# All target tiles of the adjacency build on ScalarE, LayerNorm statistics in two parts, and one early weight quarter

### What is the reference?

```python
edge_index = jnp.stack([src, dst])                       # 625 nodes of 512 features, 20000 edges
x = x + _L0_gnn_ref(_layernorm(x), edge_index, ...)      # graph convolution, 512 -> 128 -> 512
x = x + _L0_ffn_ref(_layernorm(x)[None], ...)[0]         # small FFN; see below
x = x + _L1_gnn_ref(_layernorm(x), edge_index, ...)      # three graph layers of 512 x 512
x = x + _L1_ffn_ref(_layernorm(x)[None], ...)[0]         # 16 experts, one per token

def _layernorm(x, axis=-1, eps=1e-05):
    m = jnp.mean(x, axis=axis, keepdims=True)
    v = jnp.var(x, axis=axis, keepdims=True)
    return (x - m) / jnp.sqrt(v + eps)

# _L0_ffn_ref: what it adds to its input lies in columns 128 to 160 alone
out = out.at[..., 128:144].add(2.0 * oh_lo)
out = out.at[..., 144:160].add(2.0 * oh_hi)
out = out.at[..., 160].add(carry)

# _L1_ffn_ref: every token is sent to one of 16 experts
h = gelu(xf @ w1 + bb1)      # 512 -> 2048
y = h @ w2 + bb2             # 2048 -> 512
```

### Which lines change?

ScalarE makes all four target tiles of a round (`ACT_D = 4`). ScalarE evicts both halves of the small FFN's output; VectorE meanwhile takes the statistics of columns 162 to 511 of each chunk, and those of columns 0 to 161 once the FFN's result has been added; both parts are aggregated together. The first quarter of expert 2's W2 is loaded into its own place in XT as soon as the last logits have been multiplied, and no longer into the buffer of tile 0 after its use. What had that place (`sel`, `x_row`, `x_rowB`, `y_sb`, `y_sbB`) moves into XT, xn, xs and H, with two new waits for stores to DRAM (of the sums, before ScalarE's b1T copy; of the normed rows, before the copy of `x_row`). One warming matmul is dropped.

```diff
--- before.py
+++ after.py
@@ -45,7 +45,7 @@
 LAST = NC + 2
 SW = NPAD + 2
 DW = NC + 1
-ACT_D = 3
+ACT_D = 4
 
 GE = 160
 GM, GT = 128, GE - 128
@@ -54,6 +54,7 @@
 NF = 5
 RESULT = 100
 FCOLS = 108
+CHANGED = 162
 
 NE, HID = 16, 2048
 MH = HID // 128
@@ -156,6 +157,8 @@
         fT = G[:, 0:N_NODES]
         y3T = H[:, 2 * N_NODES:3 * N_NODES]
 
+        stats2 = H[:, 2000:2000 + NCH * 12].rearrange("p (c s v) -> p c s v", c=NCH, s=2)
+
 
         feat = FB[0:NC, 0:NCH * GT].rearrange("p (c f) -> p c f", c=NCH)
         w3_T = G[:, 1792:1792 + NT * GT].rearrange("p (t n) -> p t n", t=NT)
@@ -183,11 +186,13 @@
         xTB = H[:, 2048:2048 + KD * SB_].rearrange("p (k s) -> p k s", k=KD)
         hT = FB[:, 0:MH * SA].rearrange("p (m s) -> p m s", m=MH)
         hTB = FB[:, MH * SA:MH * ROWS].rearrange("p (m s) -> p m s", m=MH)
-        y_sb = [XT[:, 1024 + b * 256:1280 + b * 256] for b in range(2)]
-        y_sbB = XT[:, 384:512]
-        sel = XT[:, 1792:1792 + NCH * SA].rearrange("p (c s) -> p c s", c=NCH)
-        x_row = XT[:, 0:256]
-        x_rowB = XT[0:2 * SB_, 512:768]
+        y_sb = [xs[:, NCH - 1, b * 256:(b + 1) * 256] for b in range(2)]
+        y_sbB = H[:, 2176:2304]
+        sel = XT[:, 2048:2048 + NCH * SA].rearrange("p (c s) -> p c s", c=NCH)
+        x_row = xn[:, NCH - 1, 0:256]
+        x_rowB = xn[0:2 * SB_, NCH - 1, 256:512]
+
+        w2_two = XT[:, 0:HID].rearrange("p (m n) -> p m n", m=4)
 
 
         maps = C[:, :, :].rearrange("p c n -> p (c n)")[:, HID:NCH * NPAD]
@@ -233,6 +238,7 @@
         s_edges, s_x, s_wconv, s_blin, s_cols = (sem(n) for n in ("edges_in", "x_in", "wconv_in", "blin_in", "cols_in"))
         s_wlin, s_ffnw, s_win, s_gw, s_bg2 = (sem(n) for n in ("wlin_in", "ffnw_in", "win_in", "gnnw_in", "bg2_in"))
         s_w1 = [[sem(f"w1_in{b}_{j}") for j in range(2)] for b in range(2)]
+        s_w2_two = sem("w2_in_tile2_quarter")
         s_w1_two, s_w2_end, s_w1q = sem("w1_in_tiles2_5"), sem("w2_in_end"), sem("tile0_w1_block_used")
         s_w2 = [[sem(f"w2_in{b}_{h}") for h in range(2)] for b in range(2)]
         s_iota, s_ident, s_rev, s_ones, s_loops, s_winz = (sem(n) for n in
@@ -376,6 +382,8 @@
             first_of_two(1)
             sp.wait_ge(s_ost, 16 * 2 * NCH)
             first_of_two(2)
+            sp.wait_ge(s_lgT, 2)
+            sp.dma_start(w2_two, W2[2, 0:HID // 2, :].rearrange("(p m) n -> p m n", p=128)[:, 0:4, :]).then_inc(s_w2_two, 16)
             sp.wait_ge(s_xst, 16 * 2 * NCH)
             sp.wait_ge(s_xrow, 1)
             first_of_two(3)
@@ -401,7 +409,7 @@
                 else:
                     sp.wait_ge(s_h, 4)
                 sp.dma_start(w1_sb[1][:, k, :], W1[bass.ds(e, 1), j * 256:(j + 1) * 256, :].rearrange("a (p r) n -> p (a r) n", r=2)[:, r, :]).then_inc(s_w1[1][j], 16)
-            for q in range(4):
+            for q in range(1, 4):
                 h, r = q // 2, q % 2
                 sp.wait_ge(s_l2, q + 1)
                 sp.dma_start(w2_sb[0][:, 4 * q:4 * q + 4, :],
@@ -694,8 +702,9 @@
                 nc.scalar.activation(ffn_features(layer, t)[:, a:b], P[:, g % 8, 0:b - a], ACT.Relu,
                                      bias=(bf_c[:, t:t + 1] if layer else 0.0)).then_inc(s_fa, 1)
 
-            act.wait_ge(s_y3, 2)
-            nc.scalar.activation(y3T[:, HALF:N_NODES], P[:, 5, 0:N_NODES - HALF], ACT.Identity, bias=b3_c[:, 0:1]).then_inc(s_y3c, 1)
+            for h, (a, b) in enumerate(HALVES):
+                act.wait_ge(s_y3, h + 1)
+                nc.scalar.activation(y3T[:, a:b], P[:, 4 + h, 0:b - a], ACT.Identity, bias=b3_c[:, 0:1]).then_inc(s_y3c, 1)
             sqrt_var()
             copy_transposed()
 
@@ -715,6 +724,7 @@
 
             nc.scalar.activation(rstd[0:1, 0:1], ones[0:1, 0:1], ACT.Gelu)
             act.sem_inc(s_ycp, 1)
+            act.wait_ge(s_ost, 16 * 2 * NCH)
             act.wait_ge(s_b1T, 1)
             nc.scalar.activation(b1T[:, :, 0:MH].rearrange("p e (q r) -> p e q r", r=8),
                                  P[:, 5, 0:256].rearrange("p (r e q) -> p e q r", r=8, q=2), ACT.Copy)
@@ -964,7 +974,7 @@
             t.then_inc(s_y3, 1)
 
 
-            keep_warm(7, C[0:NC, 0, 0:DIM])
+            keep_warm(6, C[0:NC, 0, 0:DIM])
             ln_no[0] += 1
             transpose_norm()
 
@@ -1181,17 +1191,21 @@
                     slot_tokens()
 
                 def second_a(q):
-                    if q % 2 == 0:
-                        if b or first:
+                    apart = isinstance(p, int) and i == 2
+                    if apart and q == 0:
+                        pe.wait_ge(s_w2_two, 16)
+                    elif q % 2 == 0 or (apart and q == 1):
+                        if b or first or q < 2:
                             pe.wait_ge(s_w2[b][q // 2], 16 * (p + 1))
                         else:
-                            pe.wait_ge(s_w2[0][q // 2], 16 * (p + 2))
+                            pe.wait_ge(s_w2[0][1], 16 * (p + 2))
                     elif end and q == 3:
                         pe.wait_ge(s_w2_end, 16)
                     pe.wait_ge(s_gelu, 4 * i + q + 1)
                     for m in range(4 * q, 4 * q + 4):
                         for g in range(2):
-                            mm = nc.tensor.matmul(P[g * SA:(g + 1) * SA, 7, 0:256], hT[:, m, :], w2_sb[b][:, m, g * 256:(g + 1) * 256],
+                            w2 = w2_two[:, m] if apart and q == 0 else w2_sb[b][:, m]
+                            mm = nc.tensor.matmul(P[g * SA:(g + 1) * SA, 7, 0:256], hT[:, m, :], w2[:, g * 256:(g + 1) * 256],
                                                   start=False, stop=(m == MH - 1))
                     if not more:
                         mm.then_inc(s_l2, 1)
@@ -1324,17 +1338,17 @@
 
             batch_no = [0]
 
-            def norm(chunk_ready=None, batches=ALL_CHUNKS, ahead=0):
+            def norm(chunk_ready=None, batches=ALL_CHUNKS, ahead=0, halves=False):
 
 
                 for first, end in batches:
                     for c in range(first, end):
                         if chunk_ready:
                             chunk_ready(c)
-                        last = nc.vector.bn_stats(stats[0:NC, c, :], xs[0:NC, c, :])
+                        last = nc.vector.bn_stats(stats2[0:NC, c, 0, :] if halves else stats[0:NC, c, :], xs[0:NC, c, 0:CHANGED if halves else DIM])
                     link(last)
                     for c in range(first, end):
-                        last = nc.vector.bn_aggr(mv[0:NC, c, :], stats[0:NC, c, :])
+                        last = nc.vector.bn_aggr(mv[0:NC, c, :], stats2[0:NC, c].rearrange("p s v -> p (s v)") if halves else stats[0:NC, c, :])
                     link(last)
                     ts(rstd[0:NC, first:end], mv[0:NC, first:end, 1], EPS, None, ALU.add).then_inc(s_var, 1)
                     batch_no[0] += 1
@@ -1408,8 +1422,9 @@
 
             ya, ys, ysel = sv(460, NCH, 4), sv(480, NCH, 4), sv(500, NCH, 4)
             res, oh, car = sv(520, NCH, 2), sv(540, NCH * 2, 16), sv(700, NCH)
-            dve.wait_ge(s_y3, 1)
-            ts(y3T[:, 0:HALF], P[:, 4, 0:HALF], b3_c[:, 0:1], None, ALU.add).then_inc(s_y3c, 1)
+            dve.wait_ge(s_xsum, 1)
+            for c in range(NCH):
+                nc.vector.bn_stats(stats2[0:NC, c, 1, :], xs[0:NC, c, CHANGED:DIM])
             dve.wait_ge(s_y3, 3)
             y3 = P[0:NC, 6, 0:2 * CASES * NCH].rearrange("p (c n) -> p c n", c=NCH)
             tt(ya[0:NC], y3[:, :, 0:4], madd[0:NC, :].unsqueeze(2).to_broadcast([NC, NCH, 4]), ALU.mult)
@@ -1425,10 +1440,9 @@
                     res[0:NC].rearrange("p c s -> p (c s)").unsqueeze(2).to_broadcast([NC, NCH * 2, 16]), ALU.is_equal))
             link(tt(oh[0:NC].rearrange("p (c s) n -> p c (s n)", s=2), oh[0:NC].rearrange("p (c s) n -> p c (s n)", s=2),
                     act2[0:NC, :].unsqueeze(2).to_broadcast([NC, NCH, 32]), ALU.mult))
-            dve.wait_ge(s_xsum, 1)
             tt(xs[0:NC, :, 128:160], xs[0:NC, :, 128:160], oh[0:NC].rearrange("p (c s) n -> p c (s n)", s=2), ALU.add)
             link(tt(xs[0:NC, :, 160:161], xs[0:NC, :, 160:161], car[0:NC, :].unsqueeze(2), ALU.add))
-            norm()
+            norm(halves=True)
 
 
             with dve.Fori(0, 3) as l:
@@ -1476,7 +1490,6 @@
                     link(tt(right[:, :, :, 1], level[d][0:NC], here, ALU.mult))
                     link(tt(right[:, :, :, 0], level[d][0:NC], right[:, :, :, 1], ALU.subtract))
             nc.vector.tensor_copy(oh16[0:NC], leaf[0:NC]).then_inc(s_oh, 1)
-            nc.vector.memset(x_rowB, 0.0).then_inc(s_rowB, 1)
 
             cnt16, top, big, cap, jump, extra = (sv(230 + 16 * i, NE) for i in (3, 4, 5, 6, 7, 8))
             cmp, val, le = sv(374, NE, MORE), sv(518, NCH, NE), keys
@@ -1512,8 +1525,10 @@
                 nc.vector.tensor_copy(xT[b].rearrange("p (g j) s -> p j g s", g=2),
                                       P[:, 6, 256:512].rearrange("p (j g s) -> p j g s", j=2, g=2)).then_inc(s_xTc, 1)
 
```

(2 more changed lines are left out.)

### What did one profiled run look like?

How to read it: one execution, slowest core, us unless ns; L and a number is a source line. 1 busy time by engine, 2 the same in 40 slices (tenths; PEclk the granted TensorE clock), 3 DMA queues, 4 the chain that set the end, 5 groups by cost and what they waited for, 6 DMA issues and landing times.

```text
span 568.3 us, 9997 instructions
## 1 busy us (share of the span) xinstructions
PE 527.9 (93%) x3229; PEld 286.3 (50%) x3229; DVE 184.7 (32%) x556; ACT 144.5 (25%) x508; POOL 72.6 (13%) x99
## 2 busy tenths in 40 slices
PE   5889999998999999999999899999999999788884
PEld 3546668454466475445455444445555365334432
DVE  5998998746100201366720111110011101100110
ACT  3467665022011011004202222112222122202211
POOL 4000000090000000000013122112221112112011
PEclk9999999999999999999999899999999999999998
DMA  6149941003020010227899999999999999999980
GB/s 129 15 155 431 427 171 38 1 1 94 0 75 0 1 73 0 76 66 270 306 398 418 412 424 421 422 424 422 426 423 419 419 427 413 416 421 429 422 361 18
DMA packets 26514, 145.85 MB, mean 257 GB/s; under 512 B 10479, under 2 KB 12729, under 8 KB 16882
## 3 DMA queue, kind: packets, MB, share of 16 engines
q1 hardware_dynamic: 23282, 142.92, 62.3%
q0 software_dynamic: 3200, 2.50, 2.1%
HBM read 142.38 MB, written 4.72 MB: 259 GB/s over the span
## 4 chain that ended last, share of the span: by engine, by line
PE 71%; DMA 16%; DVE 6%; issue 3%; ACT 1%; POOL 1%; DVEq 0%; ACTq 0%; SPq 0%; POOLq 0%
PE P L1194 14%; PE P L1108 14%; DMA w<-in_L_ffn_W 13%; PE P L981 9%; PE P L991 7%; PE P L811 6%; PE P L1000 4%; DMA XT<-normed_rows,C 3%; PE P L1159 2%; DVE stats L1334 2%; PE P L812 1%; DVE H L1309 1%; PE P L1172 1%; PE P L837 1%; PE P L894 1%
## 5 line engine op out<-in xcount | busy, mean ns | idle before, releaser
L1194 PE MATMUL P<-w,FB 128*64 128x256 f32 x1024 | 117.0, 385 | 5.0 <-DMA w<-in_L_ffn_W 5.0
L1108 PE MATMUL P<-w,H 128*64 128x512 f32 x448 | 100.2, 595 | 8.8 <-DMA w<-in_L_ffn_W 8.3
L1194 PEld LDWEIGHTS P<-w,FB 128*64 128x64 f32 x1024 | 72.6, 138 | 43.9 <-issue 10.6
L1597 DVE COPY H<-P 128x512 f32<-128x512 f32 x30 | 20.7, 691 | 198.8 <-PE P L1108 198.4
L737 ACT ACTIVATE FB<-P,FB 128x64 f32<-128x64 f32 x256 | 54.4, 360 | 117.4 <-PE P L1159 117.4
L1108 PEld LDWEIGHTS P<-w,H 128*64 128x64 f32 x448 | 32.1, 137 | 68.5 <-issue 57.9
L811 PE MATMUL P<-H 125*126 125x500 bf16 x176 | 56.7, 399 | 4.1 <-DVE H L1309 1.7
L1309 DVE TENSOR_SCALAR H<-iota,small 125x626 bf16<-125x626 f16 x176 | 55.9, 380 | 4.6 <-PE P L812 1.6
L981 PE MATMUL P<-G,XT 128*125 128x512 f32 x120 | 52.0, 592 | 0.0
L636 ACT ACTIVATE H<-G,small 125x126 bf16<-125x126 f16 x132 | 43.9, 391 | 26.6 <-PE P L812 23.7
L991 PE MATMUL P<-C,H 125*128 125x313 f32 (+1 forms) x160 | 42.4, 425 | 0.0
(11 more groups left out here) (313 smaller groups left out, 435.5 us busy)
## 6 DMA issues: line engine op xcount, KB each, us to landing
w<-in_L_ffn_W SPq DMA_DIRECT2D x53, 2048.0 KB, 26.1
w<-in_L_ffn_W SPq DMA_DIRECT2D x14, 1024.0 KB, 9.6
G<-in_L_gnn_W SPq DMA_DIRECT2D x3, 1024.0 KB, 5.6
G<-in_L_ffn_W SPq DMA_DIRECT2D x2, 1024.0 KB, 8.2
C<-in_L_ffn_W SPq DMA_DIRECT2D x2, 1024.0 KB, 10.3
xs<-in_L_ffn_W SPq DMA_DIRECT2D x2, 1024.0 KB, 11.1
xn<-in_L_ffn_W SPq DMA_DIRECT2D x2, 1024.0 KB, 10.7
xs<-in_x SPq DMA_DIRECT2D x1, 1120.0 KB
```

The costliest lines, as they stand in the source:

```text
L1108: mm = nc.tensor.matmul(P[g * SA:(g + 1) * SA, h, :], xT[b][:, k, :], w1a[k][:, h, g], start=(k == 0), stop=(k == KD - 1))
L1194: mm = nc.tensor.matmul(P[g * SA:(g + 1) * SA, 7, 0:256], hT[:, m, :], w2_sb[b][:, m, g * 256:(g + 1) * 256], start=False, stop=(m == MH - 1))
```

### What were the times without the change?

| what | value |
|---|---|
| time | 570.39 us median of 3 runs (569.57 to 571.41) |
| profiled execution | 570.08 us, its span 568.3 us |
| busy share of the span | PE 93%, DVE 32%, ACT 25%, POOL 13% |
| chain that ended last | PE 71%, DMA 16%, DVE 6%, issue 3% |
| longest pieces of that chain | DMA of expert weights, 35.02 us from 472.37 us and 36.66 us from 511.27 us |
| source tiles (L1309, DVE) | x176, mean 380 ns |
| target tiles by ACT (L636) | x132, mean 391 ns |
| DMA | 145.85 MB; between 400 and 430 GB/s in nearly every slice after 284 us |

### What happened to the run time?

Faster: a run takes 0.78% less time than it did.

The changed kernel takes 565.32 us (median of 4 runs, 564.45 to 566.64), the kernel before 569.98 us in the same comparison (569.43 to 571.41). The ratio is 0.9922, 95% interval 0.9897 to 0.9948: 4.66 us by the medians.

What follows compares the result with a forecast made beforehand. The prediction took the expert stage to stay bound by its weight loads, so each gain reaches the end: 4.5 + 1.7 + 2 = 8.2 us, giving 562 us, 80% between 556.5 and 567.5 us.

Steps and rivals of the forecast that it cites:

- Statistics, forecast 1.7 us: After the first FFN: 162 instead of 512 columns on the path, 1.3 us for 3.07 us; gain 1.7 us.
- Early weight quarter, forecast 2 us: Expert stage: 1.05 MB taken out of the saturated stream into an earlier hole; about 2.4 us, counted as 2 us.
- the weight stream is saturated from about 281 us on: Expert stage: weight loads fill the queues from then and carry the end; taking 1.05 MB out gives about 2.4 us.
- Fourth target tile, forecast 4.5 us: Adjacency build: ScalarE makes VectorE's target tile too, saving 0.1 us a round over 44 rounds, 4.5 us.
- a ceiling of 0.21 us: Adjacency build: VectorE's target tile, the most a round can save, 9 us over 44 rounds.
- a loop of signals between the engines: Adjacency build: TensorE starts 0.64 us after the first source tile, ScalarE 0.63 us after TensorE; about 1.27 us a round.
- The way to the other side, 576 us: Adjacency rounds at ScalarE's 1.5 us (+5 us), gathers and tile 1 delayed 2.5 us: 576 us; chance of slower 0.06.

### Why was the prediction right in its direction and too large in its sum?

The measured 565.3 us lie inside the range of 556.5 to 567.5 us, and the kernel became faster, as forecast. But the gain is 4.7 us (ratio 0.9922, 0.9897 to 0.9948) where the sum said 8.2 us.

**Main cause of the measured gain.** It is spread over three parts, of which the shorter statistics path behind the small FFN is the largest: 1.76 us in the traces. With the statistics taken in one part again the kernel took 567.28 us, 1.9 us above the changed kernel by the ratios; with the early W2 quarter undone 566.21 us, 1.4 us above; with the fourth target tile back on VectorE 566.24 us, 0.8 us above. Together that is 4.1 us, against 4.4 us for the whole by the same measure. Each of the three is uncertain by about 1.8 us, so their order rests on the traces. The whole is clear of noise.

**Statistics, forecast 1.7 us: right.** The five statistics behind the FFN's result went from 3.07 to 1.24 us, the aggregation cost 0.05 us more, and the first transpose came 1.76 us sooner after the last addition. The 350 other columns took 2.22 us in a stretch in which VectorE had waited, and ScalarE's second eviction was not delayed.

**Early weight quarter, forecast 2 us: right in kind, too large.** The megabyte did go into the hole in the traffic ahead of the expert stage, whole: soon after the end of tile 0 the weight stream was 1.05 MB ahead of the kernel before. The step that was mis-sized is "the weight stream is saturated from about 281 us on". It is not so in the first tiles of the changed kernel: the load queue waits 4.5 us for tile 1's second layer, as it did before, and now that a megabyte less is waiting in the queues they begin to run dry at 303 us. Half of the lead is gone 18 us later, and 0.5 MB at 0.42 MB/us is 1.2 us.

**Fourth target tile, forecast 4.5 us: the step that failed.** The forecast took 0.1 us a round for all 44 rounds, from a ceiling of 0.21 us and from a loop of signals between the engines that it put at 1.27 us, and it put nothing for what stands between and behind the blocks. The term measured 0.8 us by the times, with an uncertainty of 1.8 us, and 1.2 to 1.8 us in the traces where the small FFN starts. What it had wrong:

- The steady round fell from 1.385 to 1.31 us, by 0.075 us. That this is near 1.27 us is partly luck: the 1.27 us added VectorE's way to TensorE to TensorE's way to ScalarE, which is no closed circle, and did not ask what fills these ways. The chain of waits does run round a circle of pairs and tiles. With the rounds written out as constants, with the same tiles, ring and signals, the circle is gone from the chain, and a round takes 1.16 us. So 0.15 us of the 1.31 us is the queues' own control. It sits at the loop's end: within a round the tiles came 0.295 us apart, across its end 0.38 to 0.47 us. Without loops the tile that left VectorE was worth 0.17 us a round (1.33 against 1.16 us), with them 0.075 us: taking the loops away saved only 0.05 us a round while that tile was there, so most of the control had been hidden beside it. In sum the rounds became 2.3 to 2.9 us shorter.
- ScalarE, busy without a gap, came later to the copies of a finished block, and the pauses between the blocks grew by 0.7 us (by 1.6 us in the changed kernel's own profile, where the clock fell).
- Behind the build 0.36 us more was lost in VectorE's idle time. Its cause stays open.

**The way to the other side, 576 us: did not come.** ScalarE lost its slack, but a round took 1.31 us and not 1.5 us. The gather of tile 1's rows landed in 6.52 us against 6.80 us. That of tile 3's rows took 11.62 us against 10.34 us, and TensorE took them up 1.0 us later after the third aggregation's start than before; the queues moved 425 GB/s in the six microseconds that followed, against 420 before.

**A part of the profiled difference is chance.** The profiled execution of the changed kernel ran its warming matmuls ahead of the second block at a granted clock of 0.50 and started that block 0.75 us later than the kernel before; its span of 564.9 us is from the slowest of its four runs. Two other profiled kernels with the same code up to that point, one with the statistics in one part and one without the early quarter, kept 1.00 there, and their pause between the first two blocks was 7.67 us in place of 8.53 us. The expert stage varies too: from the third layer's aggregation to the end it took 330.2 to 331.7 us in five profiles with the same code there.

### What carries over to other kernels?

When a tile is moved from a saturated engine to an idle one in a short loop, price the round by the queue and not by the engine: what a loop's end costs may be hidden beside the very instruction that is moved. A mean over many tiles hides where the time goes; look at one round's tiles and at the step to the next round apart. Look also at the pauses between loops, where the engine that takes the work has other work to do.

A load taken out of a saturated stream brought only about half of its time here, since the stream later waited for a release; look at who the load queue waits for in the following tiles, and count only the bytes of lead that are left behind the last such wait.

A gain ahead of a wait for something else is lost there: rounds shorter by 7.9 us brought 2.5 us, since 5.3 us went into one wait for weights and the warming behind it.

### What did the runs show of the hardware that was not expected?

- A source tile of 626 columns (0.38 us long) and a target tile of 126 columns (0.39 us, on another engine) both came every 0.290 us without loops. In a loop of four they came 0.295 us apart within a round, with a register operation ahead of each, and 0.38 to 0.47 us apart across its end.
- The compare with branch that ends a round is recorded with 208 ns on TensorE and 56 ns on VectorE.
- TensorE's granted clock was at 0.50 in the warming matmuls from 28 to 30 us in three of the seven profiles: in the two kernels with constants, where TensorE had done nothing from 24 to 26 us, and in the changed kernel, where it had been busy for 0.51 of those 2 us. It was at 1.00 in the other four, among them two kernels with the same start as the changed one. In the first rounds, from 12 us on, pairs came every 0.52 us, with a granted clock of 1.00 in the profile's row, and every 0.27 us from 15.0 us on in one execution and from 16.5 us on in another.
